# A graph attention layer on one core: slot tables from bf16 counts and rounding, scale factors as columns of the transposed matrix, products two half steps later

## The chip, the cores and the metric

The kernel runs on one core of a Trainium2 chip. The metric is the device time of one execution in microseconds, the median of three executions for the kernel before.

## What is computed

With X = relu(layernorm(x)), N = 2048 nodes and 128 features, and a dense fp32 matrix A (adj, 2048 x 2048, mostly zeros):

```python
XW = X @ W
s_col, s_row = XW @ a[0, :128], XW @ a[0, 128:]
den = exp(leaky_relu(s_row[:, None] + s_col[None, :], 0.01))
num = A @ den
att = where(num != 0, den / num, 0)
out = x + A @ (att @ XW)
```

## The kernel before

**The idea.** exp(leaky_relu(s + c)) is one of two products of a factor of the row and one of the column, according to the sign of s + c. So the columns are sorted by their score c, in 16 blocks of 128. For a row i and a block J the sign is the same for all columns of J unless the point -s falls inside the block. A row that falls inside is *member* of that block; each block gets one or more **slots** of R = 126 member rows each, S = 32 slots in all, with two more rows in a slot for the sums (carries) of all rows above and below. `den` of a slot is relu(gp * w - np), 128 x 128, with w the column factors of the block and gp, np per row; num = A @ den is built up block by block.

**Stage 1, set-up (0 to about 88 us).** T = 16 row tiles of A are loaded into a ring of four (SP queue, L235), transposed on TensorE (L350: 16 transposes a tile, four PSUM banks) and copied by ACT into `big` (L586), which so holds A-transposed. SP stores it to DRAM in two halves of columns (`adj_t[0]`, `adj_t[1]`, eight pieces of 1 MB each, L239). SP is in order: its half-0 stores stand behind all loads; half-1 piece k waits for 2k slots. VectorE meanwhile makes the norm, XW and the scores, and then the **ranks** of the scores: for each tile t a comparison of all later columns (L751, with its sum) and one of the own tile for ties (L756); TensorE sums the compared matrices over rows (L428, count_later) after the tiles that COUNTS_AFTER names, and VectorE may be four tiles ahead of it. Then the **tables** (L775 to L883): block of each row, place in the block (prefix sums by two fp32 products L450, L451 and a scan on VectorE), number of steps, slot and row; one-hot matrices `pick_row` (L854) and `pick_step` (L856) are multiplied (L481) into index, g*p and p per slot row. The sorted w comes by a second such product (L473) from `lo_hot`, made by GpSimd (L306), and is broadcast over partitions (L490). The carries (L459) are fp32 products for each half with 128-column parts of `big`, stored by ACT behind the rows of `adj_t` (L621).

**Stage 2, the slots.** 64 steps g: two halves h of 32 slots. GpSimd gathers the slot's rows of `adj_t[h]` by index (L324), eight in flight (HALF_RING); gathers g and g + 8 share a buffer. ACT makes den(g) (L637), DEN_LEAD steps ahead. TensorE multiplies (L508, two matmuls of 512 columns, four records); VectorE adds the result into `big`'s block J (add, L893). When a block's last slot is added, VectorE scales (scale, L902), ACT makes 1/x by square, logarithm and exponential (inverse, L647 to L651), VectorE multiplies (att, L910), and TensorE forms the **product** with the rows of w * XW gathered for the block (L519), summed over blocks. A block e of half 0 comes every two steps, of half 1 every step:

```python
def scale_step(e):
    return 2 * e + T if e < T else S + e
def att_step(e):
    return scale_step(e) + 2
def product_step(e):
    return scale_step(e) + LAG
```

The engines' programs are plain loops over g in this order: TensorE slots(g), then products whose step has come; VectorE add(g), att, scale; ACT den(g + DEN_LEAD), inverse. The order is written out by hand and each engine waits on semaphores. Products left over behind step 63 are issued between the first halves of the last products.

**Stage 3.** The sums are transposed (L528), scaled (L917), multiplied with A-transposed, reloaded from DRAM (L254, L539), transposed back (L550), added to x (L949) and stored.

Of the kernel before, what the change touches and what calls it, by code (L numbers as in the profile page):

```python
# [21 lines left out]
P = 128  # L22
# [8 lines left out]


def build_gnn(nc, x, adj, w, a, out):
# [18 lines left out]
    COUNTS_AFTER = {7: (0, 1), 8: (2,), 9: (3, 4), 10: (5, 6), 11: (7, 8), 12: (9, 10), 13: (11, 12, 13, 14)}  # L52
    EXPS_AFTER = 8
# [5 lines left out]
    DEN_LEAD = 6  # L59
# [4 lines left out]
    LAG = 3  # L64
# [17 lines left out]
    with ExitStack() as ctx:  # L82
# [6 lines left out]
        adj_t = [nc.dram_tensor(f"adj_t{h}", (N + 2 * T, H), F32, kind="Internal").ap() for h in range(2)]  # L89
        adj_t_rows = [v[0:N, :].rearrange("(t p) i -> p t i", p=P) for v in adj_t]  # L90
# [4 lines left out]
        big = sb("big", [P, T, N])  # L95
        ring = sb("ring", [P, RING, N])
# [6 lines left out]
        half_slots = [ring[:, k // 2, k % 2 * H:(k % 2 + 1) * H] for k in range(HALF_RING)]  # L103
# [3 lines left out]
        pick_row = reg_w[:, :].rearrange("p (t r) -> p t r", r=P)  # L107
# [9 lines left out]
        def temp(*shape):  # L117
# [18 lines left out]
        iota_chunk = sb("iota_chunk", [P, T])  # L136
        node = sb("node", [P, T])
        prow = sb("prow", [P, 1])
        row_flag = sb("row_flag", [P, 4])
        a_t = sb("a_t", [P, 2])  # L140
# [13 lines left out]
        lo = sb("lo", [P, T])  # L154
        slot_idx = sb("slot_idx", [P, S], U32)
        slot_gp = sb("slot_gp", [P, S])
        slot_np = sb("slot_np", [P, S])
# [4 lines left out]
        before, after, iota_row, w_rep = [den_now[:, 4 + k, :] for k in range(4)]  # L162
# [3 lines left out]
        member = temp(T, T)  # L166
        member_flat = member.rearrange("p a b -> p (a b)")
# [12 lines left out]
        sort_in = reg_sq[:, 3 * T * S:4 * T * S].rearrange("p (t n) -> p t n", n=2 * T)  # L180
# [5 lines left out]
        TOTAL = (PAD + T) * T  # L186
        totals = [reg_sq[:, k * TOTAL:(k + 1) * TOTAL].rearrange("p (t b) -> p t b", b=T) for k in range(2)]
        tied = den_now[:, 0, :].bitcast(BF16)

        carry_sb = [half_slots[HALF_RING - 2 + h][:, 0:Q] for h in range(2)]  # L190
        sum_t = [big[:, T - 1, 0:H], ring[:, 3, 0:H]]
        att_sum = row_bc[:, :].rearrange("p (t f) -> p t f", f=P)
        x_again = ring[:, 0, :].rearrange("p (t f) -> p t f", f=P)
# [5 lines left out]
            later_counted max_ok top_spread shift_ok nat_ok exps_ok w_clamped xw_scaled xw_stored rank_ok lo_ok  # L199
            lo_hot_ok sort_in_ok sorted_done sorted_ok node_sorted_ok w_inv_ok bound_in_ok bound_done prefix_done  # L200
            weights_ok carry_done carry_sb_ok pick_ok pick_done slots_ok w_bc_done w_bc_ok den_ok num_done num_added
# [5 lines left out]
         compared_ok, later_counted, max_ok, top_spread, shift_ok, nat_ok, exps_ok, w_clamped, xw_scaled, xw_stored,  # L207
         rank_ok, lo_ok, lo_hot_ok, sort_in_ok, sorted_done, sorted_ok, node_sorted_ok, w_inv_ok, bound_in_ok,
         bound_done, prefix_done, weights_ok, carry_done, carry_sb_ok, pick_ok, pick_done, slots_ok, w_bc_done,
# [16 lines left out]
        def _(sp):  # L226
# [3 lines left out]
            for r in range(T):  # L230
                s = r % RING
                if r >= RING:

                    sp.wait_ge(adj_turned, (r - RING + 1) * C)
                sp.dma_start(ring[:, s, :], adj[r * P:(r + 1) * P, :]).then_inc(ld_adj[s], 16)  # L235

            def store_piece(h, k):
                t = k * PIECE_T
                sp.dma_start(adj_t_rows[h][:, t:t + PIECE_T, :],  # L239
                             big[:, t:t + PIECE_T, h * H:(h + 1) * H]).then_inc(adj_t_stored[h], 16)  # L240

            sp.wait_ge(adj_sb, T // 2 * C)
            for k in range(PIECES):
                store_piece(0, k)

# [7 lines left out]
            def reload(h, t):  # L253
                sp.dma_start(big[:, t, h * H:(h + 1) * H],  # L254
                             adj_t[h][t * P:(t + 1) * P, :]).then_inc(reloaded[h][t], 16)
# [21 lines left out]
        def _(pool):  # L277
# [8 lines left out]
            nc.gpsimd.affine_select(out=after, in_=ones[:], compare_op=ALU.is_gt, fill=0.0, base=0,  # L286
                                    pattern=[[-1, P]], channel_multiplier=1).then_inc(tri_ok, 1)
            for t, base, step, mult in ((iota_row, 0, 1, 0), (iota_step, 0, 1, 0), (iota_tile, 0, P, 0),
                                        (iota_chunk, R, R, 0), (iota_one, 1, 1, 0), (node, 0, P, 1), (prow, 0, 0, 1)):
# [9 lines left out]
            nc.gpsimd.tensor_tensor(table[:, :, 0:FO], table[:, :, 0:FO],  # L299
                                    w_nat[:].unsqueeze(2).broadcast_to((P, T, FO)), ALU.mult).then_inc(xw_scaled, 1)  # L300
            pool.wait_ge(xw_scaled, 1)
            pool.dma_start(xw_dram.rearrange("(t p) f -> p t f", p=P), table[:, :, 0:FO]).then_inc(xw_stored, 16)

# [10 lines left out]
            def gather(g):  # L314
# [4 lines left out]
                if g == HALF_RING - 1:  # L319

                    pool.wait_ge(carry_stored[1], 64)
# [650 lines left out]
```

## Time and profile before

| | us |
|---|---|
| median of 3 runs | 367.44 |
| lowest, highest | 365.55, 368.42 |
| the profiled execution | 367.79 |
| its span, first to last instruction | 366.3 |

Granted TensorE clock, mean over the span: 0.981 of full. Busy shares of the span: PE (TensorE matmul) 87%, PEld (its weight loads) 45%, DVE (VectorE) 63%, ACT (ScalarE) 49%, POOL (GpSimd) 29%; SP is the queue engine that only issues transfers. A matmul's end is modelled and matmuls overlap, so busy TensorE is not TensorE at its peak. An fp32 matmul leaves two records. The idle time in square brackets behind a row is what lay before the instruction on its engine, with what ended it.

### The profile page before, as it was taken

The page shows a single profiled execution, that of the slowest core. Times are in us where ns is not written, and L with a number is a line of the kernel's source. Part 1 is how long each engine was busy: PE and PEld are TensorE (multiplying, and loading weights), DVE is VectorE, ACT ScalarE, POOL GpSimd, SP SyncE. Part 2 cuts the span into 40 slices and gives each one's busy share as a digit, 9 for nine tenths or more (in the row PEclk, how much of TensorE's full clock was granted, in tenths as well). Part 3 has the DMA queues.
Part 4 walks back from the last instruction along what each step waited for, and adds up shares of the span by engine and source line. Part 5 has one row for each costly group of instructions (what it writes and reads, how often), then busy time and mean ns, then how long its engine had stood idle before and what let it go on. Part 6 is the DMA issues. An engine that isn't in the chain of part 4 may idle for free.

```text
span 366.3 us, 4404 instructions
## 1 busy us (share of the span) xinstructions
PE 318.6 (87%) x1391; PEld 165.1 (45%) x1391; DVE 230.9 (63%) x344; ACT 180.1 (49%) x251; POOL 108.0 (29%) x116
## 2 busy tenths in 40 slices
PE   6999985989599767888878788788999999998995
PEld 2897875768233222333333233333433334444442
DVE  2979799865057546778686877879999981001001
ACT  1528993302232219756667575469998880010100
POOL 2000142802467745566552433434300000000000
PEclk9899997999989999999999999999999999999999
DMA  7965999991979999986777777773694831110011
GB/s 260 425 242 190 412 399 412 416 369 26 341 269 382 420 420 378 348 326 248 259 272 229 242 250 240 242 229 139 237 370 132 272 115 57 57 57 2 0 57 57
DMA packets 24986, 89.74 MB, mean 245 GB/s; under 512 B 2562, under 2 KB 4996, under 8 KB 22916
## 3 DMA queue, kind: packets, MB, share of 16 engines
q1 hardware_dynamic: 14580, 53.55, 38.6%
q0 software_dynamic: 10000, 35.66, 28.1%
q10 hardware_dynamic: 384, 0.26, 0.2%
q8 instruction: 11, 0.18, 0.2%
q14 instruction: 11, 0.09, 0.1%
HBM read 70.32 MB, written 19.14 MB: 244 GB/s over the span
## 4 chain that ended last, share of the span: by engine, by line
PE 65%; DVE 18%; issue 7%; DMA 5%; DVEq 3%; ACTq 1%; ACT 0%; SPq 0%
PE ps L508 19%; PE ps L519 16%; PE ps L539 15%; DVE big L910 6%; PE ps L350 4%; PE ps L459 3%; DMA ring<-adj_t,slot_idx 3%; DVEq L887 2%; DVE reg_w L751 2%; DVE den_now L756 2%; DMA reg_w<-in_x 2%; DVE reg_sq L751 1%; DVE big L893 1%; DVE reg_w L713 1%; PE ps L481 1%
## 5 line engine op out<-in xcount | busy, mean ns | idle before, releaser
L508 PE MATMUL ps<-ring,den_now 128*128 128x512 f32 x256 | 119.2, 604 | 11.6 <-issue 6.9
L893 DVE SCALAR_TENSOR_TENSOR big<-big,goes_on,ps 128x1024 f32 x64 | 81.8, 1278 | 56.3 <-PE ps L508 55.9
L324 POOL DMA_INDIRECT ring<-adj_t,slot_idx x64 | 67.6, 1057 | 99.3 <-PE ps L508 73.3
L508 PEld LDWEIGHTS ps<-ring,den_now 128*128 128x128 f32 x256 | 47.7, 192 | 77.6 <-issue 73.2
L519 PE MATMUL ps<-big,table 128*128 128x512 f32 x128 | 62.5, 610 | 18.7 <-DVE big L910 18.5
L539 PE MATMUL ps<-big,row_bc 128*128 128x512 f32 x128 | 56.3, 594 | 2.0 <-DVE row_bc L917 1.3
L647 ACT ACTIVATE reg_sq<-big 128x1024 f32<-128x1024 f32 x32 | 33.7, 1054 | 35.8 <-DVE big L910 23.4
L637 ACT ACTIVATE den_now<-reg_w,slot_np,slot_gp 128x128 f32 x64 | 31.0, 487 | 35.8 <-PE ps L508 24.9
L519 PEld LDWEIGHTS ps<-big,table 128*128 128x128 f32 x128 | 22.1, 189 | 58.2 <-issue 48.7
L902 DVE SCALAR_TENSOR_TENSOR reg_n<-row_bc,w_inv,big 128x1024 f32<-128x1024 f32 x32 | 41.0, 1282 | 1.5
L586 ACT COPY big<-ps 128x512 f32<-128x512 f32 x64 | 32.8, 624 | 17.2 <-PE ps L350 17.2
L910 DVE TENSOR_TENSOR big<-reg_n,reg_sq 128x1024 f32<-128x1024 f32 x32 | 39.0, 1219 | 1.0 <-ACT reg_sq L651 1.0
L539 PEld LDWEIGHTS ps<-big,row_bc 128*128 128x128 f32 x128 | 24.0, 190 | 31.7 <-issue 30.1
L649 ACT ACTIVATE reg_sq<-reg_sq,eps_col 128x1024 f32<-128x1024 f32 x32 | 36.7, 1148 | 1.0
L350 PE MATMUL ps<-ident,ring 128*128 128x128 f32 x256 | 33.0, 285 | 2.1 <-ACT big L586 2.0
L651 ACT ACTIVATE reg_sq<-reg_sq 128x1024 f32<-128x1024 f32 x32 | 33.8, 1057 | 1.0
L350 PEld LDWEIGHTS ps<-ident,ring 128*128 128x128 f32 x256 | 30.2, 148 | 3.8 <-issue 2.4
L310 POOL DMA_INDIRECT table<-xw_dram,node_sorted x16 | 22.1, 1382 | 4.9 <-issue 4.9
L949 DVE TENSOR_TENSOR ring<-ps,ring 128x512 f32<-128x512 f32 x4 | 2.8, 692 | 28.0 <-PE ps L550 28.0
L917 DVE TENSOR_TENSOR row_bc<-ps,p_nat 128x1024 f32<-128x1024 f32 x2 | 2.4, 1222 | 28.0 <-PE ps L528 28.0
L678 ACT COPY ring<-ps 128x512 f32<-128x512 f32 x4 | 2.3, 586 | 35.3 <-PE ps L539 35.3
L459 PE MATMUL ps<-big,reg_n 128*32 128x256 f32 x256 | 14.4, 380 | 0.0
(168 smaller groups left out, 199.3 us busy)
## 6 DMA issues: line engine op xcount, KB each, us to landing
ring<-in_adj SPq DMA_DIRECT2D x16, 1024.0 KB, 7.6
adj_t<-big SPq DMA_DIRECT2D x16, 1024.0 KB, 13.8
big<-adj_t SPq DMA_DIRECT2D x32, 512.0 KB, 4.7
xw_dram<-table POOLq DMA_DIRECT2D x1, 1024.0 KB, 11.8
ring<-adj_t,slot_idx POOLq DMA_INDIRECT x64, 6.1
out<-ring SPq DMA_DIRECT2D x4, 256.0 KB, 2.3
adj_t<-ring ACTq DMA_DIRECT2D x8, 32.0 KB, 4.8
table<-xw_dram,node_sorted POOLq DMA_INDIRECT x16, 10.6
```

The costliest lines, as they stand in the source:

```text
L324: nc.gpsimd.indirect_dma_start(out=half_slots[k], out_offset=None, in_=adj_t[h], in_offset=bass.IndirectOffsetOnAxis(ap=slot_idx[:, s:s + ...
L350: last = nc.tensor.transpose(ps[:, C + g, k * P:(k + 1) * P], ring[:, r % RING, t * P:(t + 1) * P], ident[:])
L508: nc.tensor.matmul(ps[:, b + c, :], den_now[:, k, :], half_slots[k][:, c * CH:(c + 1) * CH], start=True, stop=True).then_inc(num_done, 1)
L519: nc.tensor.matmul(ps[:, C + h * HC + c, :], table[:, J, 0:FO], big[:, J, h * H + c * CH:h * H + (c + 1) * CH], start=(J == 0), stop=(J == ...
L539: last = nc.tensor.matmul(ps[:, c, :], att_sum[:, t, :], big[:, t, c * CH:(c + 1) * CH], start=(t == 0), stop=(t == T - 1))
L586: nc.scalar.copy(big[:, g * G:(g + 1) * G, r * P:(r + 1) * P], ps[:, C + g, :].rearrange("p (k i) -> p k i", k=G)).then_inc(adj_sb, 1)
L647: nc.scalar.activation(sq, big[:, J, h * H:(h + 1) * H], ACT.Square).then_inc(squared, 1)
L649: nc.scalar.activation(sq, sq, ACT.Ln, bias=eps_col[:, 1:2]).then_inc(logged, 1)
L651: nc.scalar.activation(sq, sq, ACT.Exp, scale=-1.0).then_inc(recip_ok, 1)
L893: V.scalar_tensor_tensor(out=part, in0=part, scalar=goes_on[:, s:s + 1], in1=ps[:, b:b + HC, :].rearrange("p b n -> p (b n)"), op0=ALU.mul ...
L902: V.scalar_tensor_tensor(out=scaled[e % 2], in0=row_bc[:, h * H:(h + 1) * H], scalar=w_inv[:, J:J + 1], in1=big[:, J, h * H:(h + 1) * H], ...
L910: V.tensor_tensor(big[:, J, h * H:(h + 1) * H], scaled[e % 2], squares[e % 2], ALU.mult).then_inc(att_ok, 1)
```

## The change

- **Ranks.** Own-tile comparison and its triangular mask in one instruction that writes into the compared matrix; TensorE counts over the own tile too; ties are no longer counted apart. The order of transposes and counts is new.
- **Tables.** `member` is bf16; sums over blocks and places come from bf16 products with matrices of ones and a triangular one, accumulated in PSUM over tiles; the numbers of steps come from a division and rounding by adding and subtracting 12582912. The slot index is picked as two bf16 parts (low: row + 1; high: tile). `pick_row` is bf16. `lo_hot` is made by ACT as relu(1 - (iota - lo)^2).
- **g*p and -p** are written by ACT as two more columns of each half of `big` (rows of 1026 elements instead of 1024, in SBUF and DRAM); so they come with the gathered row, and den takes its scale and bias from there. Row 0 of `adj_t` is an empty row for unused slot rows. A den must wait for its gather. DEN_LEAD is 3 instead of 6.
- **XW** is stored unscaled, by SP behind the half-0 stores; ACT scales each gathered XW tile by w (scale_xw) from step 9 on, every second step.
- **Order.** The w broadcast uses two PSUM banks in turn; tile 14 is transposed behind it, tile 15 behind slot 2; the half-1 carries lie in the slot loop at steps 5 to 12, their store at step 14, ACT waits for it at step 15. GpSimd's first gathers wait for the transposes that free their buffers. The two products for `sort_in` move from VectorE to GpSimd.
- **LAG** is 5 instead of 3.

```diff
-    COUNTS_AFTER = {7: (0, 1), 8: (2,), 9: (3, 4), 10: (5, 6), 11: (7, 8), 12: (9, 10), 13: (11, 12, 13, 14)}
-    EXPS_AFTER = 8
+    COUNTS_AFTER = {5: (0,), 6: (1,), 7: (2,), 8: (3,), 9: (4, 5), 10: (6,), 11: (7, 8), 12: (9, 10, 11, 12, 13, 14, 15)}
+    EXPS_AFTER = 5
+    ROW_EXP_AFTER = 12
-    DEN_LEAD = 6
+    DEN_LEAD = 3
-    LAG = 3
+    LAG = 5
+    XW_LEAD = 9
+    HX = H + 2
+    H1_TURN = {2: T - 1}
+    H1_CARRIES = {5 + k: (2 * k, 2 * k + 1) for k in range(T // 2)}
+    H1_CARRIES_AT = 14
...
             sp.wait_ge(adj_sb, T // 2 * C)
+            sp.wait_ge(values_ok, 4)
             for k in range(PIECES):
                 store_piece(0, k)
+            sp.wait_ge(xw_sb, XW_BANKS)
+            sp.dma_start(xw_dram.rearrange("(t p) f -> p t f", p=P), table[:, :, 0:FO]).then_inc(xw_stored, 16)
...
-            nc.gpsimd.tensor_tensor(table[:, :, 0:FO], table[:, :, 0:FO],
-                                    w_nat[:].unsqueeze(2).broadcast_to((P, T, FO)), ALU.mult).then_inc(xw_scaled, 1)
...
-            for t in range(T):
-                nc.gpsimd.tensor_scalar(lo_hot[:, t, :], iota_row, lo[:, t:t + 1], None,
-                                        ALU.is_equal).then_inc(lo_hot_ok, 1)
+            pool.wait_ge(hit_ok, 1)
+            for k, v in enumerate((w_nat, node)):
+                nc.gpsimd.tensor_tensor(sort_in[:, :, k * T:(k + 1) * T], wide[:, 0:T, :],
+                                        v[:].unsqueeze(2).broadcast_to((P, T, T)), ALU.mult).then_inc(sort_in_ok, 1)
...
+                else:
+                    pool.wait_ge(adj_turned, (T - RING + k // 2 + 1) * C)
...
+            for t in range(T):
+                last = nc.tensor.matmul(ps[:, 3, 0:T], ones_wide, member[:, t, :], start=(t == 0), stop=(t == T - 1))
+            last.then_inc(in_block_done, 1)
+            nc.tensor.matmul(ps[:, 2, 0:T * T], before_short, member[:, :, :], start=True, stop=False,
+                             skip_group_check=True)
+            for d in range(1, T):
+                last = nc.tensor.matmul(ps[:, 2, d * T:T * T], ones_wide, member[:, 0:T - d, :],
+                                        start=False, stop=(d == T - 1), skip_group_check=True)
...
             for g in range(STEPS):
                 slots(g)
+                if g in H1_TURN:
+                    turn_adj(H1_TURN[g])
+                if g in H1_CARRIES:
+                    pe.wait_ge(adj_sb, T * C)
+                    carries(1, 6, H1_CARRIES[g])
...
+                if g == HALF_RING - 2:
+                    act.wait_ge(carry_stored[0], 64)
+                act.wait_ge(gathered[k], 16 * (g // HALF_RING + 1))
                 J = nc.scalar.value_load(block_int[0:1, s:s + 1], min_val=0, max_val=T - 1)
                 nc.scalar.activation(den_now[:, k, :], w_bc[:, bass.ds(J * P, P)], ACT.Relu,
-                                     bias=slot_np[:, s:s + 1], scale=slot_gp[:, s:s + 1]).then_inc(den_ok, 1)
+                                     bias=half_slots[k][:, H + 1:HX], scale=half_slots[k][:, H:H + 1]).then_inc(den_ok, 1)
+
+            def scale_xw(J):
+                act.wait_ge(xw_gathered[J], 16)
+                nc.scalar.mul(table[:, J, 0:FO], table[:, J, 0:FO], w_sorted[:, J:J + 1]).then_inc(xw_ok, 1)
...
             for g in range(DEN_LEAD):
                 den(g)
+            copy_turned(T - 2)
...
+                if g in H1_TURN:
+                    copy_turned(H1_TURN[g])
+                if g == H1_CARRIES_AT:
+                    store_carries(1, 6)
+                if g == T - 1:
+                    act.wait_ge(carry_stored[1], 64)
+                if g >= XW_LEAD and (g - XW_LEAD) % 2 == 0 and g < XW_LEAD + 2 * T:
+                    scale_xw((g - XW_LEAD) // 2)
...
-                V.tensor_scalar(out_to[:, t * P:N], col_bc[:, t * P:N], score, None, ALU.is_lt, ALU.add,
-                                accum_out=counts[:, 0, t:t + 1]).then_inc(compared_ok, 1)
+                V.scalar_tensor_tensor(out=out_to[:, own], in0=col_bc[:, own], scalar=score, in1=before, op0=ALU.is_lt,
+                                       op1=ALU.mult, accum_out=counts[:, 1, t:t + 1]).then_inc(compared_ok, 1)
+                if t < T - 1:
+                    V.tensor_scalar(out_to[:, (t + 1) * P:N], col_bc[:, (t + 1) * P:N], score, None, ALU.is_lt, ALU.add,
+                                    accum_out=counts[:, 0, t:t + 1]).then_inc(compared_ok, 1)
...
-            d, src = 1, 0
-            while d < T:
-                link(V.tensor_tensor(total[1 - src][:, PAD:, :], total[src][:, PAD:, :],
-                                     total[src][:, PAD - d:PAD - d + T, :], ALU.add))
-                src, d = 1 - src, 2 * d
...
+            link(V.tensor_scalar(own_steps, ps[:, 3, 0:T], 1.0 / R, (R - 1) / (2.0 * R), ALU.mult, ALU.add))
+            link(V.tensor_scalar(own_steps, own_steps, MAGIC, None, ALU.add))
+            link(V.tensor_scalar(own_steps, own_steps, MAGIC, 1.0, ALU.subtract, ALU.max))
```

## Rows read from the trace of the kernel before

**Rows 1.** Page, chain that ended last: share of the span by engine, tile and line.

```profile
PE ps L508 19%; PE ps L519 16%; PE ps L539 15%; DVE big L910 6%; PE ps L350 4%; PE ps L459 3%; DMA ring<-adj_t,slot_idx 3%; DVEq L887 2%; DVE reg_w L751 2%; DVE den_now L756 2%; DMA reg_w<-in_x 2%; DVE reg_sq L751 1%; DVE big L893 1%; DVE reg_w L713 1%; PE ps L481 1%
```

**Rows 2.** Windows: length, busy us (instructions) of each engine, PEclk, DMA share, GB/s.

```profile
36.60:81.30 44.70, 38.16 (x483) 32.15 (x481) 36.99 (x102) 24.01 (x47) 15.86 (x19) 0.92 1.01 409
...
81.30:88.70 7.40, 5.92 (x53) 5.93 (x54) 6.21 (x21) 0.85 (x2) 0.00 (x0) 1.00 0.05 18
```

**Rows 3.** Timeline, ACT and POOL queues: start, us, instruction [idle before].

```profile
75.30 5.11 ACTq L621 DMA_DIRECT2D adj_t<-ring  x4
...
88.76 1.09 POOL L324 DMA_INDIRECT ring<-adj_t,slot_idx  x1 [16.51 <-issue]
```

**Rows 4.** Chain of waits in order of time: start, us, what.

```profile
98.55 10.70 PE ps L508 x20
...
109.42 11.37 DMA ring<-adj_t,slot_idx
...
278.28 1.72 PE ps L508 x4
...
282.00 1.72 PE ps L508 x4
```

**Rows 5.** Windows of the slot loop, columns as in rows 2.

```profile
109.42:143.40 33.98, 26.53 (x57) 9.59 (x57) 19.21 (x16) 10.88 (x19) 20.67 (x22) 1.00 1.02 408
...
137.57:239.83 102.26, 84.80 (x188) 34.39 (x189) 75.09 (x63) 65.78 (x80) 47.95 (x40) 1.00 0.80 275
```

**Rows 6.** Timeline of the ranks.

```profile
39.40 1.81 DVE L751 TENSOR_SCALAR_CACHE_REDUCE reg_w<-reg_n,c_nat 128x1536 bf16<-128x1536 f32 x1 [2.57 <-PE ps L428]
...
44.57 3.62 POOL L299 TENSOR_TENSOR table<-table,w_nat 128x2048 f32<-128x2048 f32 x1
...
44.75 3.58 DVE L756 SCALAR_TENSOR_TENSOR den_now<-reg_n,c_nat,den_now 128x128 bf16<-128x128 f32 x1
...
54.56 2.05 ACT L586 COPY big<-ps 128x512 f32<-128x512 f32 x4 [0.44 <-PE ps L350]
...
57.65 0.34 DVE L756 SCALAR_TENSOR_TENSOR den_now<-reg_n,c_nat,den_now 128x128 bf16<-128x128 f32 x1
```

**Rows 7.** Timeline of the tables.

```profile
67.71 7.11 PE L459 MATMUL ps<-big,reg_n 128*32 128x256 f32 x128
...
78.62 2.29 DVE L854 TENSOR_TENSOR reg_w<-reg_n,den_now 128x2048 f32<-128x2048 f32 x1 [2.56 <-PE ps L473]
...
82.78 3.81 PE L481 MATMUL ps<-reg_sq,reg_w 128*128 128x96 f32 x32 [1.53 <-DVE reg_sq L856]
```

**Rows 8.** DMA issues from 173.7 to 180.15 us: count, KB each, us to landing.

```profile
ring<-adj_t,slot_idx POOLq DMA_INDIRECT x2, 4.2
```

**Rows 9.** Page, costliest groups: count | busy us, mean ns | idle before.

```profile
L637 ACT ACTIVATE den_now<-reg_w,slot_np,slot_gp 128x128 f32 x64 | 31.0, 487 | 35.8 <-PE ps L508 24.9
```

**Rows 10.** Timeline of one period of half 0, and one add behind an add.

```profile
109.72 1.28 DVE L893 SCALAR_TENSOR_TENSOR big<-big,goes_on,ps 128x1024 f32 x1 [0.38 <-DVE big L893]
...
201.47 1.28 DVE L893 SCALAR_TENSOR_TENSOR big<-big,goes_on,ps 128x1024 f32 x1 [1.66 <-PE ps L508]
...
202.67 1.22 DVE L910 TENSOR_TENSOR big<-reg_n,reg_sq 128x1024 f32<-128x1024 f32 x1
...
203.80 1.28 DVE L902 SCALAR_TENSOR_TENSOR reg_n<-row_bc,w_inv,big 128x1024 f32<-128x1024 f32 x1
...
204.03 1.96 PE L519 MATMUL ps<-big,table 128*128 128x512 f32 x4 [1.07 <-DVE big L910]
...
205.00 1.27 DVE L893 SCALAR_TENSOR_TENSOR big<-big,goes_on,ps 128x1024 f32 x1
```

**Rows 11.** DMA from 118 to 126 us, and the queue of the carries, 72 to 84 us.

```profile
DMA packets 900, 3.35 MB, mean 419 GB/s; under 512 B 81, under 2 KB 81, under 8 KB 900
...
q10 hardware_dynamic: 192, 0.13, 3.4%
```

**Rows 12.** Page, all DMA packets of the execution by size.

```profile
DMA packets 24986, 89.74 MB, mean 245 GB/s; under 512 B 2562, under 2 KB 4996, under 8 KB 22916
```

More of the change, by code:

```diff
@@ L285, in _ @@
                                     pattern=[[1, P]], channel_multiplier=-1).then_inc(tri_ok, 1)
[L286 to L289, printed above, removed]
+            for t, base, step, mult in ((iota_row, 0, 1, 0), (iota_low, -P, 1, 0), (iota_step, 0, 1, 0),
+                                        (iota_tile, 0, P, 0), (iota_one, 1, 1, 0), (node, 0, P, 1), (prow, 0, 0, 1),
+                                        (prow_one, 1, 0, 1)):
                 nc.gpsimd.iota(t[:, :], pattern=[[step, t.shape[1]]], base=base, channel_multiplier=mult,
@@ L590, in _ @@
             nc.scalar.activation(std, mean_var[:, :, 1], ACT.Sqrt, bias=eps_col[:, 0:1]).then_inc(std_ok, 1)
-            for r in range(4):
+            for r in range(3):
                 copy_turned(r)
+            act.wait_ge(wa_done, 1)
+            act.wait_ge(tri_ok, 9)
+            nc.scalar.copy(before_short, before).then_inc(shorts_ok, 1)
+            nc.scalar.copy(ones_wide, ones[:]).then_inc(shorts_ok, 1)
+            copy_turned(3)
             for c in range(C):
@@ L611, in _ @@
-                if r == EXPS_AFTER + 1:
-                    act.wait_ge(row_sb, C)
-                    nc.scalar.activation(row_bc[:], row_bc[:], ACT.Exp, scale=STEEP,
-                                         bias=shift[:, 1:2]).then_inc(exps_ok, 1)
+                    exponentials()
+                if r == ROW_EXP_AFTER:
+                    row_exponentials()
+            act.wait_ge(lo_ok, 1)
+            for t in range(T):
+                nc.scalar.activation(lo_hot[:, t, :], iota_low, ACT.Square,
+                                     bias=minus_lo[:, t:t + 1]).then_inc(lo_square_ok, 1)
@@ L616, in store_carries @@
+            act.wait_ge(lo_square_ok, T)
+            nc.scalar.activation(lo_hot[:, :, :], lo_hot[:, :, :], ACT.Relu, scale=-1.0,
+                                 bias=ones[:, 0:1]).then_inc(lo_hot_ok, 1)
+            copy_turned(T - 3)
             def store_carries(h, bank):
@@ L850, in _ @@
-            link(V.scalar_tensor_tensor(out=place, in0=full, scalar=-float(R), in1=place, op0=ALU.mult, op1=ALU.add))
-            link(V.tensor_tensor(in_step, by_tile(node_step, S), by_block(iota_step[:], T), ALU.is_equal))
-            dve.wait_ge(sorted_done, 1)
-            loose(V.tensor_tensor(pick_row, by_tile(place, P), by_block(iota_row, T), ALU.is_equal))
-            for f, v in enumerate((node[:], gp_nat[:], p_nat[:])):
-                V.tensor_tensor(pick_step[:, :, f * S:(f + 1) * S], in_step, by_tile(v, S),
-                                ALU.mult).then_inc(pick_ok, 1)
```

293 lines of the change are left out of this document (143 added, 150 removed).

## The prediction

> **What bounds the kernel now.** I read the chain of waits first, then windows of the engines and the DMA, then the timeline where the windows change character. By the chain, the slot products (L508), the attention products (L519) and the last products (L539) are half of the span, all on TensorE [rows 1]. Five stretches with different limits lie behind that.
>
> (a) Up to 81.3 us: normalisation, ranks and tables beside the loading of A, its transposes and the store of A-transposed, half 0. From 36.6 to 81.3 us the DMA engines are full: share 1.01 at 409 GB/s for 44.7 us. Then they are nearly idle, share 0.05 for 7.4 us [rows 2]: the tables are not ready, and the first gather goes out at 88.76 [rows 3]. (b) 98.55 to 109.4: six slot products that start late, then a wait for a gather that needs 11.4 us [rows 4]. (c) 109.4 to 143.4: twelve slots in 33.98 us, 2.83 each, DMA share 1.02 while TensorE is busy 26.5 of 34 us: the store of half 1 and the gathers share the DMA [rows 5]. (d) 137.6 to 239.8: sixteen periods of two slots and one product, 102.26/16 = 6.39 us each; here PE is busy 84.80/16 = 5.30, DVE 4.69, ACT 4.11 per period and the DMA 80% [rows 5], so no resource is full; it is a loop of waits. (e) 240 to 297: one slot and one product each 3.71 us [rows 4], then the last products, 128 fp32 ones on TensorE.
>
> **The change, part by part.** Sums are made against the profiled execution, 367.79 us (span 366.3), which lies 0.1% above the median 367.44 of three.
>
> *Ranks.* VectorE counts tile by tile until 58.0 us. The comparison of the own tile is merged with the masked one, so each of sixteen plain comparisons loses 128 columns. At 1.81 us for 1536 columns a column costs 1.18 ns: 16 x 0.15 = 2.4 us. The count of tile 0 on TensorE moves from behind tile 7 to behind tile 5; that removes the 2.57 us wait of row 39.40. GpSimd's product of XW with w goes: while it ran (3.62 us) a VectorE instruction of two SBUF inputs that elsewhere needs 0.34 us lasted 3.58: 3.2 us [rows 6]. That is 8.2 us, but not all of it can be had: VectorE runs four tiles ahead of the counts at most, a count follows a transposed tile, and a tile costs ACT 2.05 us of copies [rows 6], now behind the exponentials, which move to tile 5 and gain four small copies. Taking 2.05 us a tile from 39.4 on, tile 12 is turned at about 52 and the ranks stand at about 54.5: 3.5 to 4 us gained.
> The Trainium skill, "SBUF — State Buffer", section "SBUF: two separate sides", calls the port pair of VectorE and GpSimd an exclusive lock, held for a whole instruction, for a VectorE instruction with two SBUF inputs beside a GpSimd one that reads SBUF. The 3.58 us row agrees. By that rule the two products for sort_in, now on GpSimd, would hold VectorE in turn; at 3.62 us for 2048 columns they are 0.45 us each, at most 0.9 us.
>
> *Tables.* Removed from VectorE's path: the scan over totals, two memsets and a copy, three compare-and-reduce pairs, two of three pick products, and the 2.56 us wait of the pick_row comparison, since pick_row no longer overwrites the operand of the sort products. Added: four short rounding operations and the halved pick_row (the same 2.29 us in two) [rows 7]. On TensorE two fp32 products become 1 + 15 wide and 16 narrow bf16 ones. The trace has no bf16 product of such width beside one-column counts; bounds are 0 and 3.8 us (32 fp32 products of up to 128 columns, the pick products [rows 7]); I take 2.5. Forecast in absolute time: counts by block at 62, pick operands at 70.5 (82.8 before). But TensorE is then still in the half-0 carries (7.11 us, from about 64 to 71) and the sort products (as many instructions as the pick products' 3.81): 74.8. The pick products, now 32 bf16 ones of 32 columns, take 0 to 3.8, say 2, so the slot table stands at about 77, eleven before the present first gather. lo_hot goes from GpSimd to ACT: sixteen squares and one long Relu, 7 to 11 us behind lo at 58, is hidden by the carries that end at 71. If it weren't, each microsecond past 71 would count.
>
> *First gather.* Two other things hold it: the store of half 0 and the four ACT stores of carries. The first drains at 81.3 now; in front of that, the first piece of half 1 and the XW store (1 MB each, 2.5 us each at 409 GB/s) go behind it, while the loads after tile 6 are issued 1 to 3 us later; 77 to 79. The carries are there at 71, their four issues took 5.11 us on ACT while the DMA was full [rows 3], plus about 4 to land: 80 to 81. So the first gather goes from 88.8 to about 81, lands in 4.2 us where the DMA is not full [rows 8], with the XW store beside it say 4.5, and its den, 0.49 us [rows 9], follows: it is now scaled by columns of the gathered row, so it can't be made ahead of it. Slot 0 at 86.3 instead of 98.55. ACT's four issues also stand ahead of its copy of w_sorted, and so ahead of the broadcast of w; that ends near 81, under the same cover.
>
> *Moved into the slot loop.* Tile 15 is turned after slot 2 (2 us) and gathers 6 and 7 on GpSimd's queue wait for it, as do all behind them. ACT copies tile 14 only after den(2), tile 15 after den(5). That puts gathers 6 and 7 at about 93.5 and slot 6 at 101, where it was at 109.4: of the 12.2 us gained 8.4 are left. The half-1 carries (half of these matmuls stood at 78 to 95 us; 128 of them cost 7.11 us as those of half 0 [rows 7]) lie at slots 5 to 12, 0.9 us each. A slot with them takes TensorE 2.6 us, under the 2.83 us that the DMA sets. Without that cover they cost up to 7 us. Their store and ACT's wait for it lie at slots 14 and 15; ACT has three dens in hand, 8 us.
>
> *Stage (c)* keeps 2.83 us a slot: the same queues share the same DMA. The store has one more MB left; 1.5 us of it is paid after.
>
> *LAG 5.* The loop in (d): product, slots A and B (3.45 us), add A at 201.47, att at 202.67, and the product waits 1.07 us for att at 204.03; scale, add B at 205.00; slots of the next A only behind the product; then VectorE stands idle 1.66 us for them [rows 10]. With the product two half steps later att has been ready for 3 us or more. What is late next: VectorE itself, 1.20 + 1.13 + 1.20 by the starts and 1.66 for an add straight behind an add (1.28 and 0.38, row 109.72) = 5.19; TensorE 5.30; coupled over two periods (slots B, product, slots A at 1.75 each, 0.3, 3.53, 1.48 = 10.56) 5.28. DMA: 80% of 6.39 is 5.1. I take 5.3; ends 5.2 and 5.8, as several resources sit within 5%, and ACT gets one more scaling per period (a den's 0.5 us: 4.11 to 4.6). 16 x 5.3 + 1.5 = 86.3 instead of 102.3: 16.0 us.
> *Stage (e)* is VectorE's: add, att, scale start to start 3.71 us (282.00 - 278.28, [rows 4]) while two products need 3.45. LAG gives nothing. But five instead of three attention products are left behind the last slot, where TensorE has no gap; one has the columns of a slot's, 1.72 us [rows 4]: 2 x 1.72 = +3.4 us.
>
> *DMA rows of 4104 bytes.* A gather and a store piece now move rows of 1026 elements, at starts that are no multiple of the old 4096. No transfer here shows such rows. Lower end: nothing (8 bytes in 4096). Upper end: each row becomes two packets, the second as dear as the mean packet of the full stretch, 8 us x 16 engines / 900 = 142 ns; the nearest row is the carries' small packets, 34 ns (3.4% of 12 us x 16 engines / 192) [rows 11]. I take nothing, since the page counts 2070 packets of 8 KB or more (24986 less 22916), the 2048 rows of A: such rows go whole [rows 12].
> The Trainium skill speaks against the change here: "DMA: Bandwidth & Descriptors", section "How a descriptor splits into AXI transactions", says that a descriptor which doesn't start on a 256-byte boundary reads from the boundary below it and pays those beats. An estimate by that page: 124 bytes more on 4104, about 4% in gathers, some 2 us in all; the time would be 349.
>
> **Sum:** -8.4 (start, after what is given back) - 16.0 + 3.4 = -21.0; 367.8 - 21 = 346.8, and from the median the same to 0.4: **347 us**.
>
> **Rivals.** (1) *Cheaper start, 341 us.* If tile 15 and the carries don't hold slot 6, the 12.2 us of slot 0 stay, and 2 more of the tables. For it: the gathers' issues on GpSimd are short (20.67 us for 22 [rows 5], 0.94 each). Against: the order of queues above. 0.12.
> (2) *DMA or a queue holds (d), 355 us.* Period 5.8: 16 x 0.5. For it: 80% share at 6.39 becomes 96% at 5.3, and GpSimd and VectorE share a port in the same stretch. Against: eight slots of look-ahead, 20 us. 0.14.
> (3) *LAG does nothing, 364 us.* Period stays 6.39, because slots wait for num_added rather than the product for att: -8.4 + 3.4 + 1.5 = -3.5. Against: row 204.03 has the product waiting for att. 0.06.
> (4) *Slower: rows split.* With p ns for each extra packet: stores of half 0 and of the shared stage and 12 gathers, some 352 rows' worth per engine, 0.352p us; in (d) 256 extra packets a period, 0.016p us on 5.1, of which 0.2 is free, sixteen times: 0.256p - 3. Together 21 us at p = 40 ns; above that the kernel is slower, and at 142 ns it takes over 420 us. At 34 ns it gives 364. Against: 8192-byte rows aren't split. 0.04 for slower, 0.02 for the cheap form.
> The forecast has 0.62.
>
> **Range and chances.** Forecast alone: 343 to 352. To leave out no more than 2 in 10 it takes in most of (1) and (2): 338 to 359. Within 1% is about what a measurement of this kernel can tell from none (the three runs lie 0.8% apart). Faster by over 1%: all but (4) and a piece of (3), 0.94; within 1%: 0.02; slower: 0.04.
>
> **What would show it.** Right: first gather near 81, slot 0 near 86, slot 6 near 101; no DMA gap before the gathers; 2.8 us a slot in (c); a period near 5.3 in (d) with no wait of L519's successor for att; 3.71 in (e); five products in the tail; rank instructions without the 3.58 us one; L324's packets per gather as before. Wrong: a period over 5.6 (see who waits: den behind a gather on ACT, or slots for adds), slots held by carries or by ACT's wait at slot 15, or packets of 8 bytes in the DMA list.

## The result

The changed kernel takes **389.76 us** (median of 4 runs, 389.18 to 390.42) for 366.81 before: **1.062 times the time, 95% interval 1.057 to 1.067**. The forecast was 347 us (338 to 359). The profiled execution has a span of 387.4 us for 366.3, at a mean granted clock of 0.944.

Windows of the changed kernel, columns as in [rows 2]:

```profile
60.00:95.88 35.88, 20.77 (x265) 16.79 (x262) 12.06 (x38) 9.30 (x20) 0.00 (x1) 0.79 1.10 230
...
114.00:168.00 54.00, 35.55 (x182) 12.63 (x180) 18.68 (x16) 7.08 (x17) 24.69 (x27) 0.97 1.05 322
189.00:257.00 68.00, 67.93 (x155) 28.14 (x154) 61.90 (x52) 53.31 (x73) 36.88 (x31) 1.00 0.87 301
```

Read the last two columns of the first line against 1.01 and 409 GB/s in [rows 2]: the DMA engines are as full as before and move little more than half. The second line answers to the stage of [rows 5] with 408 GB/s. The third is the stage behind the stores: its DMA is no slower for its share than before (0.87 and 301 for 0.80 and 275), though the gathers read the new rows.

Its timeline (start, us, instruction, idle before and what ended it):

```profile
73.97 0.98 PE L491 MATMUL ps<-reg_sq 128*128 128x32 bf16 x32
...
75.06 0.19 DVE L914 TENSOR_TENSOR slot_idx<-block_of,ps 128x32 uint32<-128x32 f32 x1 [2.65 <-PE ps L491]
...
95.88 1.19 POOL L331 DMA_INDIRECT ring<-adj_t,slot_idx  x1 [36.35 <-DMA adj_t<-big]
...
102.22 7.05 PE L520 MATMUL ps<-ring,den_now 128*128 128x512 f32 x12 [20.27 <-ACT den_now L686]
```

The slot table is ready at 75.06 us, earlier than forecast, but the first gather leaves at 95.88, held by the store of half 0 (88.76 in [rows 3]). Slots wait for ACT's weights, and these for gathers. The chain of waits has the store in one piece, where before it had none, and later the slots of half 1 (L520) at 3.71 us from start to start:

```profile
59.96 34.94 DMA adj_t<-big
...
298.05 1.96 PE ps L520 x4
...
301.76 1.95 PE ps L520 x4
```

The DMA from 66 to 90 us:

```profile
DMA packets 1564, 5.45 MB, mean 227 GB/s; under 512 B 143, under 2 KB 271, under 8 KB 1562
...
q1 hardware_dynamic: 1370, 5.30, 105.6%
```

A packet of the store took 1.056 x 24 us x 16 / 1370 = 296 ns. The kernel before, from 66 to 81 us:

```profile
q1 hardware_dynamic: 1581, 6.10, 99.9%
```

That is 152 ns. The packets still hold a whole row.

### The profile page after: what moved, and what is told of

It is laid out like the page before. It is cut to its first block, busy times and chain, and to the rows that moved or that the text cites. A ratio compares the mean times of both kernels' runs of the same rounds, so it can differ in the third digit from the quotient of the medians.

```text
span 387.4 us, 4565 instructions
## 1 busy us (share of the span) xinstructions
PE 322.6 (83%) x1435; PEld 164.8 (43%) x1435; DVE 218.9 (57%) x328; ACT 190.2 (49%) x291; POOL 89.2 (23%) x100
## 4 chain that ended last, share of the span: by engine, by line
PE 57%; DMA 25%; DVE 6%; ACT 4%; issue 3%; SPq 2%; ACTq 1%; POOL 0%; DVEq 0%; POOLq 0%
PE ps L520 22%; PE ps L551 15%; PE ps L531 13%; DMA ring<-adj_t,slot_idx 13%; DMA adj_t<-big 9%; PE ps L358 3%; SPq L249 2%; ACT big L610 2%; DMA adj_t<-reg_sq 2%; DMA reg_w<-in_x 2%; DVE big L928 1%; DVE reg_w L779 1%; PE ps L403 1%; PE ps L412 1%; PE ps L420 1%
## 5 line engine op out<-in xcount | busy, mean ns | idle before, releaser
L520 PE MATMUL ps<-ring,den_now 128*128 128x512 f32 x256 | 127.4, 629 | 46.1 <-ACT den_now L686 43.2
L520 PEld LDWEIGHTS ps<-ring,den_now 128*128 128x128 f32 x256 | 47.2, 198 | 118.1 <-issue 83.7
L331 POOL DMA_INDIRECT ring<-adj_t,slot_idx x64 | 65.0, 1015 | 128.3 <-PE ps L520 79.1
L686 ACT ACTIVATE den_now<-reg_w,ring 128x128 f32 x64 | 30.8, 485 | 73.7 <-DMA ring<-adj_t,slot_idx 50.6
L551 PE MATMUL ps<-big,row_bc 128*128 128x512 f32 x128 | 58.0, 608 | 5.0 <-issue 3.7
L531 PE MATMUL ps<-big,table 128*128 128x512 f32 x128 | 60.0, 592 | 0.0
L531 PEld LDWEIGHTS ps<-big,table 128*128 128x128 f32 x128 | 24.2, 189 | 30.8 <-issue 30.8
L702 ACT ACTIVATE reg_sq<-reg_sq,eps_col 128x1024 f32<-128x1024 f32 x32 | 36.8, 1149 | 1.0
L358 PEld LDWEIGHTS ps<-ident,ring 128*128 128x128 f32 x256 | 29.0, 144 | 3.7 <-issue 2.7
L316 POOL DMA_INDIRECT table<-xw_dram,node_sorted x16 | 20.1, 1259 | 4.9 <-issue 4.9
L710 ACT COPY ring<-ps 128x512 f32<-128x512 f32 x2 | 1.2, 586 | 33.0 <-PE ps L531 33.0
L471 PE MATMUL ps<-big,reg_n 128*32 128x256 f32 x256 | 16.3, 382 | 1.2 <-issue 1.2
```

The lines of the kernel that those rows point to most:

```text
L331: nc.gpsimd.indirect_dma_start(out=half_slots[k], out_offset=None, in_=adj_t[h], in_offset=bass.IndirectOffsetOnAxis(ap=slot_idx[:, s:s + ...
L358: last = nc.tensor.transpose(ps[:, C + g, k * P:(k + 1) * P], ring[:, r % RING, t * P:(t + 1) * P], ident[:])
L520: nc.tensor.matmul(ps[:, b + c, :], den_now[:, k, :], half_slots[k][:, c * CH:(c + 1) * CH], start=True, stop=True).then_inc(num_done, 1)
L531: nc.tensor.matmul(ps[:, C + h * HC + c, :], table[:, J, 0:FO], half_of(h, J, c * CH, CH), start=(J == 0), stop=(J == T - 1), skip_group_c ...
L551: last = nc.tensor.matmul(ps[:, c, :], att_sum[:, t, :], half_of(c // HC, t, c % HC * CH, CH), start=(t == 0), stop=(t == T - 1))
L702: nc.scalar.activation(sq, sq, ACT.Ln, bias=eps_col[:, 1:2]).then_inc(logged, 1)
```

## The experiments

All kernels with a ratio stand against the kernel before on the same chip. First **the row length alone, both ways, and the lag alone**, with a test of stores by themselves.

**b_rows1026**, the kernel before with

```diff
+    HX = H + 2
...
-        big = sb("big", [P, T, N])
+        big = sb("big", [P, T, 2 * HX])
```

and so for the ring, the DRAM tensors and store_piece; the two columns are constants that nobody reads.

> The kernel before with rows of 1026 elements in SBUF, in the ring and in DRAM (two idle columns in each row), and nothing else changed. If the rows' layout is the cause (theories A, B or C): the 16.8 MB of stores go at about 230 GB/s instead of 409, so the store of half 0 ends some 16 us later, near 97 us, the stage with the store of half 1 has slots of 3.6 us instead of 2.83 (16 of them: +12), and the kernel takes about 385 to 392 us. If the order of the work is the cause (D): 367 us within 1%.

Measured: 390.36 us, ratio 1.064 (1.058 to 1.069). 24 us from 8 bytes a row. Its first gather and a window in the store of half 0:

```profile
100.04 1.09 POOL L329 DMA_INDIRECT ring<-adj_t,slot_idx  x1 [27.59 <-DMA adj_t<-big]
```

```profile
60.00:82.00 22.00, 21.19 (x246) 16.21 (x246) 16.70 (x48) 4.78 (x9) 10.56 (x16) 0.85 1.06 233
```

The order of the work is that of the kernel before, so rival D falls for this part.

**a_rows1024**, the changed kernel with

```diff
-    HX = H + 2
+    HX = H
...
-                act.wait_ge(gathered[k], 16 * (g // HALF_RING + 1))
...
-                                     bias=half_slots[k][:, H + 1:HX], scale=half_slots[k][:, H:H + 1]
+                                     bias=slot_np[:, s:s + 1], scale=slot_gp[:, s:s + 1]
```

and with it the index, g*p and p picked per slot row by fp32 products, as in the kernel before.

> The changed kernel with rows of 1024 elements as before: g*p and p are picked by the product per slot as in the kernel before, and ScalarE's weights don't wait for the gathered rows; all other parts of the change (counts, order, lag of 5, short tables) stay. If the rows' layout is the cause: first gather near 81 us, slots 2.83 us apart, 345 to 352 us. If the order is the cause (D): within 1% of the changed kernel, 386 to 393 us.

Measured: 354.88 us, 0.970 (0.962 to 0.978), 34.9 less than the changed kernel. That is 2.9 us above the range that the layout theory gave, and over 30 below that of the order (D). Its four executions fall into two pairs, 352.2 and 352.6, 357.2 and 357.2; the trace is of the fastest. Windows and first gather:

```profile
60.00:82.00 22.00, 19.55 (x230) 16.34 (x230) 12.86 (x35) 7.25 (x17) 0.00 (x0) 0.83 0.98 379
82.00:90.00 8.00, 7.20 (x51) 5.68 (x50) 0.97 (x7) 4.99 (x10) 5.71 (x6) 1.00 0.60 183
90.00:100.00 10.00, 9.86 (x35) 5.29 (x36) 5.33 (x5) 5.76 (x13) 3.42 (x5) 1.00 0.71 255
```

```profile
82.76 1.19 POOL L329 DMA_INDIRECT ring<-adj_t,slot_idx  x1 [22.94 <-DVE slot_np L898]
```

**b_lag5**: the kernel before with `LAG = 5` for 3.

> The kernel before with the products five half steps behind (LAG 5 for 3) and nothing else. If the lag is what shortens the period of two slots and a product: period 10.6 us for 12.8 in the stage without stores, -16 us there, +3.4 us for two more products in the tail: 354 us. Rival: the period is set by something else that the change moved (the rows' constants read from the gathered rows, the weights), and the lag alone gives nothing but its tail: 367 to 370 us.

Measured: 354.77 us, 0.966 (0.961 to 0.972): -11.7 us, as expected. So all else that a_rows1024 has of the change comes to nothing by the medians (354.88), and by its two pairs to no more than 2.6 us either way, though its first gather is 6 us earlier. Starts of the add of some slots (us), read from VectorE's timeline, show where that goes:

| kernel | slot 0 | 6 | 15 | 31 |
|---|---|---|---|---|
| before | 101.1 | 113.4 | 134.3 | 185.6 |
| b_lag5 | 101.3 | 113.7 | 134.3 | 177.7 |
| a_rows1024 | 89.9 | 106.5 | 132.5 | 175.3 |
| a1024_turn0 | 90.4 | 104.0 | 128.0 | 171.7 |
| a_rows1028 | 90.4 | 111.2 | 136.0 | 183.5 |
| b_rows1026 | 109.2 | 120.9 | 149.3 | 208.6 |
| changed kernel | 105.9 | 126.5 | 160.3 | 212.0 |

a_rows1024 is 11.4 us ahead of b_lag5 at slot 0, 7.2 at slot 6, 1.8 at slot 15. My reading: up to slot 15 the DMA engines set the pace; their work is the same, and from 82 to 100 us they idle 3.2 + 2.9 us, since the store of half 1 waits for tile 15, now in the slot loop (issued at 96.4 us).

**a1024_turn0** tests that on a_rows1024:

```diff
-    H1_TURN = {2: T - 1}
+    H1_TURN = {0: T - 1}
```

> a_rows1024 with the last tile of A turned behind slot 0 for slot 2. In a_rows1024 the store of half 1 is issued at 96.4 us, 13.6 us after the first gather, and the DMA engines are busy 60 to 71% from 82 to 100 us, then full until slot 15 at 132.5 us. If these empty DMA engines are where the early start is lost: the store begins near 91 us, gathers 6 and 7 some 4 us earlier, slot 15 at 127 to 129 us and the kernel takes 350 to 352 us. Rival: the stage is bound by the order slot by slot, and the time stays at 355 us.

Measured: 348.28 us, 0.951 (0.948 to 0.954). Slot 15 comes at 128.0, as expected, from a store issued at 93.6 us (expected near 91); the time is 1.7 us below the range. The two traces differ by 3.4 us in span, the medians by 6.6, as a_rows1024's spread so widely.

**The stores by themselves.** Four kernels compute nothing of the layer and store 2048 rows per group; each was timed once.

> No part of the layer is computed: the kernel writes x to the output and then stores 2048 rows per group from SBUF to DRAM, 8 DMAs of 256 rows in flight, each group alone (8.39 MB for rows of 4096 bytes). Groups in order: rows of 4096 bytes at a pitch of 4096 (1); 4104 at 4104 from SBUF rows that also lie at 4104 (2); 4104 at 4104 from SBUF rows at 4608 (3); 4096 at 4104 (4); 4104 at 4608 (5); 4096 at 4096 from SBUF 8 bytes off (6); 4096 at 4608 (7); 4112, 4128, 4160, 4352, 4608 each at its own pitch (8 to 12); as (1) again (13); then loads of the rows of 4096 at 4096, 4104 at 4104, 4104 at 4608; then the store of 2048 rows of 512 bytes from SyncE and again from GpSimd. Theory A (the place in DRAM: a row that starts or ends off a boundary is written slowly): 2, 3 and 4 take 36 us (230 GB/s), 1, 6, 7, 13 take 21 us (400 GB/s), 5 lies between as only its ends are off. Theory B (the length): 2, 3, 5 take 36 us and 4 takes 21 us. Theory C (the SBUF side): 2 and 6 take 36 us, 3, 4 and 5 take 21. Rival D (the layout is innocent, the kernel's order is at fault): all 21 us. Loads are 21 us by all of them. Of 8 to 12, A expects the first one that is fast to tell the boundary.

> As m_rows (nothing of the layer is computed, x goes to the output; 2048 rows per group, 8 DMAs in flight), now to tell which place of a row in DRAM is slow. At a pitch of 4608 bytes, so that no two rows touch: rows of 4096 bytes that start 0, 4, 8, 16 and 32 bytes past the boundary (1 to 5), of 4088 bytes 8 past it (6), of 4104 bytes 8 past it (7); 4096 at 4104 (8), 4104 at 4104 (9), 4120 at 4120 (10); 2048 bytes 0 and 8 past (11, 12), 512 bytes 0 and 8 past (13, 14). Theory S (a start off a multiple of 16 bytes is slow, whoever the neighbour is): 2, 3, 6 and 7 are slow, 40 us or more since all their rows are off where only every second one was in m_rows, 1, 4, 5 take 22 us, 10 is like 9. Theory N (two rows that share a piece of DRAM in flight disturb each other): 1 to 7 all take 22 us, and only 8, 9, 10 take 30 to 40. If the cost is per row, 12 loses as many us to 11 as 3 to 1; if per byte, half.

> As m_rows (nothing of the layer is computed, x goes to the output; 2048 rows per group, 8 DMAs of 256 rows in flight). Rows at a pitch of their own length in one DRAM tensor: 4096, 4088, 4100, 4104, 4108, 4112, 4120, 4136, 4168, 4616 bytes (1 to 10); 4104 in a tensor of its own (11); 4104 at 4104 with the neighbouring rows 16p to 16p+15 in one partition, so that rows that meet in DRAM are not in one DMA (12); 4080 bytes at a pitch of 4104 (13), 4104 at 4112 (14). m_rows2 refuted the start (8 bytes past a boundary cost nothing at a pitch of 4608) and showed 4120 at full rate. Theory N (neighbouring rows of one DMA, written at the same time, meet in one piece of DRAM): 12 takes 22 us where 4 takes 38 to 44; 13, with a gap of 24 bytes, is faster than 4. Theory K (a remainder of a few bytes past 4096): 3, 4 and 5 slow, 2 and 6 to 10 fast, 12 slow as 4. Theory T (the place of that tensor in DRAM, not the pitch): 4 fast in the common tensor, 11 slow.

> As m_rows (nothing of the layer is computed, x goes to the output; 2048 rows per group, 8 DMAs of 256 rows). Each pitch is the row's own length unless said: 4072, 4080, 4088, 4092, 4104, 4152, 2056, 2040, 3080 bytes (1 to 9); 4096 bytes at a pitch of 8200 (10) and of 8192 (11); 4096 and 4104 one DMA at a time, each waited for (12, 13); 4104 two at a time (14). m_rows3 leaves one reading, that the pitch alone decides, slow at 4088 and 4104 and not at 4100, 4108 or 4112. Theory P (only 8 bytes off 4096): 3 and 5 take 37 to 45 us, all else scales with its bytes (22 us for 4096, 11 for 2048). Theory Q (8 bytes off any multiple of 1024 or 2048): 7, 8, 9 and 10 are slow too. If the loss comes from several DMAs in flight on neighbouring tiles, 13 is no slower than 12; if it is inside one DMA (rows that the 16 engines write at the same time), 13 is as much slower than 12 as 4104 is than 4096 with 8 in flight.

The us of a group are the difference of two starts of SyncE's issues (for the last group of a kernel, up to the end of the span):

| bytes of a row at a pitch of | us |
|---|---|
| 4096 at 4096 | 22.2 (m_rows, twice, and m_rows3) |
| **4104 at 4104** | **39.5, 43.5, 37.4, 37.1; from SBUF rows 4608 apart 37.3; in a tensor of its own 38.9** |
| **4088 at 4088** | **44.5, 44.3** |
| 4096 at 4104 (m_rows, m_rows2); 4080 at 4104 | 31.5, 36.8; 31.8 |
| 4104 at 4608, at 4112 | 22.3, 22.8 |
| 4096 at 4608, starting 4, 8, 16, 32 bytes off | 22.3 each |
| 4072, 4080, 4092, 4100, 4108, 4112, 4120 | 22.4 to 23.3 |
| 4136, 4152, 4168, 4616 | 22.5 to 25.5 |
| 2040, 2056, 3080; 2048 at 4608 | 13.5, 13.4, 17.6; 12.5 |
| 4096 at 8192, at 8200 | 22.2, 23.1 |
| 4104 at 4104, partition p holding rows 16p to 16p + 15 | 56.7 |
| loads: 4096 at 4096, 4104 at 4104, 4104 at 4608 | 22.7, 24.1, 22.8 |

Three of the lines, timeline of m_rows3, where 4108 at 4108 (138.52) and 4112 (161.68) stand behind 4104 (101.15):

```profile
101.15 9.27 SPq L50 DMA_DIRECT2D flat<-right  x8
138.52 8.66 SPq L50 DMA_DIRECT2D flat<-left  x8
161.68 8.66 SPq L50 DMA_DIRECT2D flat<-right  x8
```

The DMA of m_rows in the group of 4096 (12.15 to 34.34 us) and in that of 4104 (34.34 to 73.80 us):

```profile
DMA packets 2176, 8.39 MB, mean 378 GB/s; under 512 B 128, under 2 KB 128, under 8 KB 2176
...
q1 hardware_dynamic: 2176, 8.39, 95.6%
```

```profile
DMA packets 2176, 8.41 MB, mean 213 GB/s; under 512 B 128, under 2 KB 128, under 8 KB 2176
...
q1 hardware_dynamic: 2176, 8.41, 102.4%
```

The packets are the same in number; one lasts 297 ns for 156. Theories B and C (length, SBUF side) fall with m_rows: 4104 at 4608 is fast, 4096 at 4104 is slow, and a source 8 bytes off costs nothing (22.2). A (a start or end off a boundary) and its narrower form S fall with m_rows2, where rows that start 4 to 16 bytes off are fast, and theories N (neighbours in one DMA) and T with m_rows3: with neighbours apart it got slower still, and the slow pitch is slow in either tensor. Of K, 4100 and 4108 were foretold slow and are fast, and 4088, foretold fast, is slow. Q (8 bytes off any multiple of 1024) falls with m_rows4, where 2040, 2056, 3080 and the pitch of 8200 take little more than their share of bytes. What is left is P: **of the pitches tried, those 8 bytes above and below 4096 are slow for stores, also for shorter rows (31.5 to 36.8 us at 4104); loads at 4104 lose 7%.** It is inside one DMA: one at a time, each waited for, 4096 takes 31.6 us and 4104 47.1 (m_rows4; two at a time 43.4). Why that pitch, the runs don't show. A collision of rows that several engines write at the same time would fit; it was only argued.

**a_rows1028**: the changed kernel with the columns kept and the rows two idle columns longer.

```diff
-    HX = H + 2
+    HX = H + 4
...
```

The rest of the edit fills the idle columns and moves three small tables.

> The changed kernel with rows of 1028 elements (4112 bytes, multiples of 16) for 1026, two idle columns more; g*p and -p still travel as columns and ScalarE's weights still wait for the gathered rows. m_rows wrote 4112-byte rows at the full rate. If the 8 bytes off 16 are the whole loss: within 2% of a_rows1024's 354.9 us, 350 to 360 us, first gather near 82.8 us. If the columns cost something of their own (weights that wait for gathers, ScalarE's wait at slot 15): up to 11 us more than a_rows1024, which is the part of the changed kernel's loss (34.9 us against a_rows1024) that b_rows1026 doesn't show (23.9 us): 366 us.

Measured: 361.81 us, 0.987 (0.985 to 0.989). 28.0 us of the changed kernel's time are its pitch. 6.9 us over a_rows1024 remain, between the two forms of the expectation. Its first gather left at 80.32 us, and slot 0 started at 86.48. TensorE's waits from 86 to 190 us (us in total, times, longest), in a_rows1028 and in a_rows1024:

```profile
PE ps L524 <- ACT den_now L691: 14.3, 5, 4.7
```

```profile
PE ps L516 <- ACT den_now L671: 3.0, 4, 1.9
```

**What the columns cost.** a1028_turn0_lag4, a1024_turn0_lag4 and a1024_turn0_lag3 are a_rows1028 and a_rows1024 with the early turn and `LAG = 4` or `LAG = 3`; a1024_wait adds to a1024_turn0_lag4

```diff
+                act.wait_ge(gathered[k], 16 * (g // HALF_RING + 1))
                 J = nc.scalar.value_load(block_int[0:1, s:s + 1], min_val=0, max_val=T - 1)
```

> The changed kernel with rows of 1028 elements, the last tile behind slot 0 and a lag of 4: the columns kept, all else as in a1024_turn0_lag4 (344.8 us). a_rows1028 took 6.9 us more than a_rows1024. If the columns cost that by themselves (weights behind the gathers): 350 to 353 us. If it was the late gather of slot 6 (9.0 us from slot 5 to 6 there, 5.1 in a_rows1024), which the early turn mends: 345 to 347 us.

> a1024_turn0_lag4 (344.8 us) with one more wait: ScalarE's weights of a slot wait until the slot's gathered rows have landed, though they take nothing from them (rows of 1024 elements, g*p and p from the tables). The columns cost 10.0 us there (a1028_turn0_lag4, 354.8 us), and ScalarE's wait of 4.6 us for the carry rows stood in front of 3.8 us of idle TensorE. If the wait for the gathers is what the columns cost (no weights in hand, as the gathers land just in time while the store of half 1 runs): 353 to 356 us. If it is the other work of the columns (bytes, copies, short tables): 345 to 347 us.

Measured: a1028_turn0_lag4 354.82 us (0.969, 0.966 to 0.971), so the columns cost 10.0 us by themselves (344.83 without them); a1024_wait 357.10 us (0.974, 0.970 to 0.978), 12.3 over a1024_turn0_lag4. Each lies 1 to 2 us above the form of the expectation that came true. The wait alone costs all that the columns do and 2.3 us more. That would fit what the columns give back: with them the first gather leaves at 80.80 us, in a1024_wait at 83.39. In a1028_turn0_lag4, ACT's wait for the carries and the idle TensorE behind it:

```profile
142.15 0.40 ACT L696 ACTIVATE table<-table,w_sorted 128x128 f32<-128x128 f32 x1 [4.60 <-DMA adj_t<-reg_sq]
```

```profile
143.39 2.76 PE L524 MATMUL ps<-ring,den_now 128*128 128x512 f32 x4 [3.79 <-ACT den_now L691]
```

In a1024_turn0_lag4 ACT waits 4.1 us at that place too, and TensorE's waits for weights from 86 to 190 us are 1.3 us in all: there the weights run three slots ahead.

> a1024_turn0 (348.3 us) with the products four half steps behind for five. If a lag of four already fills the period of 10.6 us: one product less in the tail, 346.6 us. If the wait for the scaled block is longer than one more slot covers: up to 6 us more, 354 us.

Measured: **344.83 us, 0.941 (0.938 to 0.944)**, faster than both kernels and 3.5 us better than lag 5. Only 1.7 of that is the product less in the tail, as expected. The rest is the period, which the expectation took as equal: the scalings of half 0 follow each other by 5.15 us with lag 4 (179.05, 184.20, 189.35) and by 5.17 and 5.39 in turn with lag 5, 0.13 less on the mean, sixteen times: about 2 us.

> a1024_turn0 (348.3 us) with the products three half steps behind as in the kernel before: all of the changed kernel's shorter start, none of its lag. If start and lag add up: 366.5 us less the start's part, 354.8 - 348.3 = 6.5 us, is 360 us. If lag 4 is better than 5 (344.8 us) because the tail shrinks and lag 3 goes on so: 342 to 346 us.

Measured: 361.65 us, 0.988 (0.982 to 0.994). The start is worth 4.8 us here and 6.5 beside lag 5 (b_lag5 less a1024_turn0); from lag 3 to 5 it is 13.4 us, to 4 16.8. They add up within 2 us. Lag 3 was expected at 360.

**The early turn with slow rows**, and the spread of the slow stores.

> The changed kernel (rows of 1026 elements) with the last tile turned behind slot 0 for slot 2. It has DMA engines at 0.55 from 96 to 113 us, as the store of half 1 is issued at 111.8 us only, behind the turn at 109. Issued near 105 us, the slow store (36 us for a half) ends 6 us earlier: 383 us. If the place of the turn doesn't matter: 390 us.

> The changed kernel itself, on the chip of the other runs of this call. If the slow stores go at the same rate on every chip: 388 to 392 us. If their rate varies from chip to chip, which m_rows (39.5 us for 4104 at 4104) and m_rows2 (43.5) suggest: up to 400 us, with a first gather between 96 and 104 us.

> The same edit as a_turn0 (last tile turned behind slot 0 for slot 2, rows of 1026 elements), beside the changed kernel on one chip. a_turn0 took 400.7 us, its first gather was already 8 us late at a point up to which both kernels are alike. If the early turn costs nothing and only that chip's rate differed: within 2% of after_again, or up to 6 us less. If the early turn makes it slower: 10 us more than after_again.

Measured: a_turn0 400.72 us (1.090), then on another chip after_again 390.58 and a_turn0_b 386.65. On one chip the early turn gains 3.9 us. a_turn0, expected at 383 us, misled: its first gather left at 103.98 us, before the edit could act, since the store of half 0 ran at 183 to 196 GB/s. So the rate of the slow pitch varies, by 14.1 us for one and the same kernel, while the kernel before stays within 1% on all four chips. That the chip decides it isn't shown: m_rows2 and m_rows4 ran on the chip of a_turn0 and took 43.5 and 37.1 us for the same rows, in different DRAM tensors.

## Why the prediction was wrong

1. **The step that failed is "DMA rows of 4104 bytes ... I take nothing".** Its argument was sound as far as it went: rows go whole, and they did. But it took the number of packets for the only price, and the duration of a stored packet doubled: 296 ns for 152. That cost 23.9 us in the kernel before (b_rows1026) and 28.0 in the changed one. The gathers, for which I had feared, cost nothing that shows: behind the stores the DMA moves as many bytes for its share as before. Rival (4) had the right side, at 0.04, and the wrong mechanism: no row was split, and its 352 rows' worth per engine counted gathers in. That its bound of 142 ns a row was close to the 141 to 144 ns that a stored row lost is luck. None of the signs of being wrong names a longer packet.
The Trainium skill, "DMA: Bandwidth & Descriptors", section "How a descriptor splits into AXI transactions", says that a descriptor off a 256-byte boundary reads from the boundary below it; from that the prediction estimated 4% on gathers and 2 us. For loads the size is about right: 4104-byte rows lose 1.5 us in 8.4 MB (7%) at a pitch of 4104, where most start off a boundary, and 0.15 at 4608, where none does. The kernel's loss is another: stores off a boundary at other pitches lose 0 to 1.1 us, stores at this one 15 to 21. The measurement decides.

2. **"ACT has three dens in hand, 8 us" failed.** The sum had the columns at half a microsecond of latency at slot 0. A weight that waits for its own gather can't be in hand while the gathers land just in time, so ACT's waits become TensorE's: 6.9 us for the columns in all (a_rows1028), 10.0 with the early turn and lag 4, where the wait alone was put to the test and gave 12.3.

3. **"Of the 12.2 us gained 8.4 are left" was mis-sized.** The start itself came as forecast once the pitch was out of the way: first gather at 80.3 (forecast 81) and slot 0 at 86.5 (86.3) with rows of 1028, 82.8 and 87.8 with rows of 1024. But slot 6 ran at about 105 (1024) for 101, and by slot 15 1.8 us were left. The prediction also misread where it stood before: 109.4 in the chain is a gather, and the add of slot 6 started at 113.4, which puts its product near 111.5; 101 would have been a gain of 10.5, and 6.9 came. "2.83 us a slot" was right (26.0 us for 9 slots, 2.89), but the store of half 1 began 13.6 us behind the first gather, and the one MB more that I priced at 1.5 us was DMA work that had lost its free time. As written the start gives 0 by the medians; with tile 15 behind slot 0, 4.8 to 6.5.

4. **The lag was right, though not at its best value.** Period forecast 5.28 to 5.3; the changed kernel has its products at 188.74 and 199.30, 10.56 for two periods. b_lag5 gives -11.7 where the sum has -16.0 + 3.4 = -12.6. The five products of the tail and 3.71 us a slot stand in the chain. A lag of 4 gives the shorter period (5.15) and the shorter tail.

5. The ranks (54.8 us for 54.5), the pick products (0.98 us for 2) and the slot table (75.1 for 77) came as forecast or better, and all of that lay under the store.

Together: -11.7 (lag) + 0.1 (rest of the change as ordered) + 6.9 (columns) + 28.0 (pitch) = +23.3. These are the steps from the kernel before over b_lag5, a_rows1024 and a_rows1028 to the changed kernel, so that they add up is no test; the step of 0.1 is uncertain by about 2.5, the others by 1 to 2.5 us.

## What to carry to other kernels

Count a transfer by the duration of its packets, not by their number: when a DRAM pitch moves off a power of two, measure the stores at the new pitch alone (a test of a dozen groups runs in 0.4 ms) and pad if it is slow; 8 bytes more a row repaired 28 us here. A value that travels with data can't be prepared ahead of them, so price the lead that is lost wherever a stage runs just in time. In a stage that the DMA sets, an earlier start counts only if the queue that feeds it starts earlier too.

## What was not expected of the hardware

Stores to DRAM at a pitch of 4104 or 4088 bytes run at half to 0.6 of the rate (8.4 MB in 37 to 45 us for 22.2), at 4072, 4080, 4092, 4100, 4108 and 4112 at full rate; starts 4 to 32 bytes off at a pitch of 4608 and an SBUF source 8 bytes off cost nothing; loads at 4104 lose 7%. The rate of the slow stores differs between runs (190 to 249 GB/s from 60 to 95 us in the kernels), and what decides it is open.
